# Graph attention and MLP: the last sums and the tail of the last half head move behind the first four value tiles of the MLP stage

## The chip, the core and the metric

The program runs on one core of a Trainium2 chip. The engines of the core are TensorE (PE, matmuls into the eight banks of PSUM), VectorE (DVE), ScalarE (ACT), GpSimd (POOL) and SyncE (SP, which issues transfers). Each runs its own queue of instructions in order and waits on semaphores. The metric is device time in microseconds (us), the median of the runs; the time before is 1099.45.

## What is computed

Two residual layers of graph attention on x of 2048 rows (nodes) by 512, with a dense 2048 x 2048 adjacency. The second has 8 heads of 64 columns, an ELU, and a four-layer MLP, 512 to 256 to 128 to 256 to 512:

```python
h = jnp.maximum(_layernorm(x, axis=-1), 0.0)
x = x + _L0_gnn_ref(h, adj, ...)
h = jnp.maximum(_layernorm(x, axis=-1), 0.0)
x = x + _L1_gnn_ref(h, adj, ...)

# _L1_gnn_ref
Wh = jnp.einsum('nf,hfd->hnd', x, W)
e = jax.nn.leaky_relu(e_src[:, :, None] + e_dst[:, None, :], ALPHA)
e = jnp.where(adj[None] > 0, e, NEG)
att = jax.nn.softmax(e, axis=-1)
h = jax.nn.elu(jnp.einsum('hnm,hmd->hnd', att, Wh))
enc = jnp.transpose(h, (1, 0, 2)).reshape(x.shape[0], -1)
out = jax.nn.relu(enc @ W1.T + b1)
out = jax.nn.relu(out @ W2.T + b2)
out = jax.nn.relu(out @ W3.T + b3)
out = out @ W4.T + b4
```

## The kernel before

The program is a row of blocks, one after another: a first transform, the attention of layer 0, a middle transform, the attention of layer 1 (`attention` with 8 heads and `UNITS` = 2), and the MLP (`mlp`). Every block ends with a barrier: each engine branches to the end, drains, and none goes on to the next block until all five have arrived. The branches of the attention's end have line 171.

**Attention.** The 2048 query rows are taken in two halves per head; a half is 8 tiles of 128 rows, in two groups of 4 tiles, each group in four banks of PSUM (group 0 in banks 0 to 3, group 1 in banks 4 to 7). PE sums a group over all source tiles with bf16 matmuls (L624, L625); three partial columns a value and two variants of the weights stand side by side, so that `drain` (L403, its instruction at L418) adds them up into `sums` with one TENSOR_REDUCE per group. The steps behind it are in `normalise` and `elu`: times the ratio, add, reciprocal of the denominator, blend with the mean of all rows for nodes without neighbours, Exp, min, max, and the head's 64 columns of the value tensor `v` are there. For the last half of the last head these steps don't fit into the attention, so at the block's end DVE does only the two drains (L555), waits for them (L557), and the block ends. The steps themselves, here called the tail, stand in `mlp` on `its`, the tiles 8 to 15 (L1510 to L1538), with Exp on ACT (L1480). They count on the semaphore `tail`.

**MLP.** The 16 tiles of `v` are taken in 4 chunks of `CT` = 4 tiles. All matmuls are float32r in three passes over a high and a low part (`split_matmul`, L46 to L48), so each operand has to be split. Per tile `enc`: PE turns it with four transposes into bank `it % 2` (L1550), ACT copies it to the high part (L1455), DVE takes the low part as the difference (L1488). Tile 2 and later wait until DVE has read the bank. Per chunk there are three hidden layers (`hidden`, n = 0, 1, 2, named layers 1, 2 and 3 here): PE's matmuls, ACT's relu into a full and a high part (L1467, two instructions a half), DVE's low part (L1494). They use banks 2 and 3, bank 4, and banks 6 and 5. The fourth layer (`fourth`) is per tile and adds onto x, which lies in the memory of `mask` and is loaded by SP at the stage's start; the result is stored from there. Weights are split in five pieces `weights(k)`: high on ACT (L1470), low on DVE (L1506).

`schedule` sets the order in all three engines: layer 1 of chunk c, tiles 0 and 1 of chunk c+1 with the fourth layer of chunk c-1 between, layer 2, tiles 2 and 3, layer 3. Ahead of it stands a head of its own for tiles 0 to 3. On PE this head starts with 8 filler matmuls (`keep_warm`, L657, on a constant, result unused), and after each tile come 3 more. On DVE the tail's steps stand among the splits: in the order of the code weights 0, ratio, tile 0, add, tile 1, weights 1, reciprocal, mean product, small product, tiles 2 and 3, product, add, weights 2 to 4, min, max. PE's tile 8 is the first that needs the last head's columns of the tail (`v_ready`).

Of the kernel before, what the change touches and what calls it, by code (L numbers as in the profile page):

```python
# [11 lines left out]
ALU = mybir.AluOpType  # L12
ACT = mybir.ActivationFunctionType
AX = mybir.AxisListType
# [4 lines left out]
NT = N // P  # L19
# [32 lines left out]
def attention(nc, tag, H, D, UNITS, m_chunks, dve_tiles, first_dve_tiles, mask, v, sc, small, g, s_rows, s1_rows, t_buf, u_buf, s1,  # L52
# [15 lines left out]
    D1 = D + 1  # L68
# [102 lines left out]
    with nc.Block() as block:  # L171
# [119 lines left out]
        def _(dve):  # L291
# [256 lines left out]
            if mean is None:  # L548
                dve.wait_ge(scaled_by_pool, H - 1)
                for group in range(2):  # L550
                    drain(H - 1, 0, group, 1)
                normalise(PAIRS - 1, 1, part=0)
            else:
                elu(PAIRS - 1, 1, part=0)
                for group in range(2):  # L555
                    drain(UNITS * H - 1, 1, group, 1)
                dve.wait_ge(group_free, NG * UNITS * H + NG)  # L557

        @block.tensor
        def _(pe):  # L560
# [818 lines left out]
def mlp(nc, tag, x, x2_dram, out, raw_14, raw_23, wT, b4, v, enc_parts, o, o_parts, sums, ratio, mean, e_col, one_minus_e, ident, ps, sem):  # L1379
# [50 lines left out]
    def run(enc, hidden, fourth):  # L1430
        chunk = lambda f: lambda c, n: f(c, n) if 0 <= c < NT // CT else None
        for c in range(NT // CT + 1):
            schedule(c, chunk(lambda a, n: enc(CT * a + n)), chunk(hidden), chunk(lambda a, n: fourth(CT * a + n)))

    with nc.Block() as block:  # L1435
# [13 lines left out]
        @block.scalar  # L1449
        def _(act):  # L1450
            def enc(it):
                act.wait_ge(turned, it + 1)
                if it >= 8 and it % CT == 0:
                    act.wait_ge(layer[0], 2 * (it // CT - 1))
                act.activation(enc_parts[0][:, it // CT % 2, :, rows(it % CT)],  # L1455
                               ps[:, it % 2, :].rearrange("p (k i) -> p k i", i=P), ACT.Copy).then_inc(enc_high, 1)

            def hidden(c, n):
                for h in range(HALVES[n]):
                    act.wait_ge(layer[n], HALVES[n] * c + h + 1)  # L1460
                    if c:
                        act.wait_ge(low[n], HALVES[n] * (c - 1) + h + 1)
                        if h == 0:
                            act.wait_ge(*((layer[1], c), (layer[2], 2 * c), (l4, CT * c))[n])
                    bias = b_col[:, BIAS[n] + h:BIAS[n] + h + 1]
                    for to in (o[n], o_parts[n][0]):
                        act.activation(to[:, h, :], ps[:, BANK[n][h], :], ACT.Relu, bias=bias).then_inc(high[n], 1)  # L1467

            def weights(k):
                act.activation(wH[:, rows(k, F)], raw[k], ACT.Copy).then_inc(w_high, 1)  # L1470

            weights(0)
            enc(0)
            weights(1)
            for it in range(1, CT):
                enc(it)
            for k in range(2, 5):
                weights(k)
            act.wait_ge(tail, 7)
            act.activation(sums[:, its, D1 + 1:2 * D1], sums[:, its, 0:D], ACT.Exp).then_inc(exp_ready, 1)  # L1480
            run(enc, hidden, lambda it: None)

        @block.vector
        def _(dve):
            def enc(it):
                dve.wait_ge(enc_high, it + 1)
                at = (slice(None), it // CT % 2, slice(None), rows(it % CT))
                nc.vector.tensor_tensor(enc_parts[1][at], ps[:, it % 2, :].rearrange("p (k i) -> p k i", i=P),  # L1488
                                        enc_parts[0][at].bitcast(fp32), ALU.subtract).then_inc(enc_low, 1)

            def hidden(c, n):
                for h in range(HALVES[n]):
                    dve.wait_ge(high[n], 2 * (HALVES[n] * c + h + 1))
                    nc.vector.tensor_tensor(o_parts[n][1][:, h, :], o[n][:, h, :], o_parts[n][0][:, h, :].bitcast(fp32),  # L1494
                                            ALU.subtract).then_inc(low[n], 1)

            def fourth(it):
                dve.wait_ge(x_loaded[it // CT], 16)
                nc.vector.tensor_tensor(x[:, it, :], x[:, it, :], b4[:, :], ALU.add).then_inc(xb_ready, 1)  # L1499
                dve.wait_ge(l4, it + 1)  # L1500
                dve.wait_ge(xb_ready, it + 1)
                nc.vector.tensor_tensor(x[:, it, :], ps[:, BANK4[it % 2], :], x[:, it, :], ALU.add).then_inc(y_ready, 1)  # L1502

            def weights(k):
                dve.wait_ge(w_high, k + 1)
                nc.vector.tensor_tensor(wL[:, rows(k, F)], raw[k], wH[:, rows(k, F)].bitcast(fp32),  # L1506
                                        ALU.subtract).then_inc(w_low, 1)

            weights(0)
            nc.vector.tensor_tensor(sums[:, its, D1:2 * D1], sums[:, its, D1:2 * D1],  # L1510
                                    ratio[:, its, LAST:H].to_broadcast([P, nt, D1]), ALU.mult).then_inc(tail, 1)
            enc(0)
            dve.wait_ge(tail, 1)
            nc.vector.tensor_tensor(sums[:, its, 0:D1], sums[:, its, 0:D1], sums[:, its, D1:2 * D1], ALU.add).then_inc(tail, 1)  # L1514
            enc(1)
            weights(1)
            dve.wait_ge(tail, 2)
            nc.vector.reciprocal(sums[:, its, D1:D1 + 1], sums[:, its, D:D1]).then_inc(tail, 1)
            nc.vector.tensor_tensor(sums[:, its, D1 + 1:2 * D1],  # L1519
                                    mean[:, LAST * D:H * D].unsqueeze(1).to_broadcast([P, nt, D]),  # L1520
                                    e_col[:, its].unsqueeze(2).to_broadcast([P, nt, D]), ALU.mult).then_inc(tail, 1)
            dve.wait_ge(tail, 4)
            nc.vector.tensor_tensor(sums[:, its, D1:D1 + 1], sums[:, its, D1:D1 + 1],
                                    one_minus_e[:, its].unsqueeze(2), ALU.mult).then_inc(tail, 1)
            enc(2)
            enc(3)
            dve.wait_ge(tail, 5)
            nc.vector.tensor_tensor(sums[:, its, 0:D], sums[:, its, 0:D],
                                    sums[:, its, D1:D1 + 1].to_broadcast([P, nt, D]), ALU.mult).then_inc(tail, 1)
            dve.wait_ge(tail, 6)  # L1530
            nc.vector.tensor_tensor(sums[:, its, 0:D], sums[:, its, 0:D], sums[:, its, D1 + 1:2 * D1], ALU.add).then_inc(tail, 1)
            for k in range(2, 5):
                weights(k)
            dve.wait_ge(exp_ready, 1)
            nc.vector.tensor_scalar(sums[:, its, D1 + 1:2 * D1], sums[:, its, D1 + 1:2 * D1], 1.0, -1.0, ALU.min,
                                    ALU.add).then_inc(tail, 1)
            dve.wait_ge(tail, 8)
            nc.vector.tensor_tensor(v[:, its, LAST * D:H * D], sums[:, its, 0:D], sums[:, its, D1 + 1:2 * D1],  # L1538
                                    ALU.max).then_inc(v_ready, 1)
            run(enc, hidden, fourth)  # L1540

        @block.tensor
        def _(pe):
# [9 lines left out]
            def hidden(c, n):  # L1553
                if n == 0:
                    pe.wait_ge(enc_low, CT * (c + 1))
                else:
                    pe.wait_ge(low[n - 1], HALVES[n - 1] * (c + 1))
                if c == 0:
                    pe.wait_ge(w_low, (2, 3, 3)[n])
                for h in range(HALVES[n]):  # L1560
                    if c:
                        pe.wait_ge(high[n], 2 * (HALVES[n] * (c - 1) + h + 1))
                    if n == 2 and h == 1 and c:
                        pe.wait_ge(y_ready, CT * c - 1)
                    left = ([w_at(W1 + 256 * k + P * h, P) for k in range(KT)], [w_at(W2 + P * k, P) for k in range(2)],
                            [w_at(W3 + P * h, P)])[n]
                    right = ([(enc_parts[0][:, c % 2, k, :], enc_parts[1][:, c % 2, k, :]) for k in range(KT)] if n == 0
                             else [(o_parts[n - 1][0][:, k, :], o_parts[n - 1][1][:, k, :])
                                   for k in range(HALVES[n - 1])])
                    split_matmul(nc, ps[:, BANK[n][h], :], left, right).then_inc(layer[n], 1)  # L1570
# [12 lines left out]
                              for k in range(2)],  # L1583
                             [w_at(W4 + 512 * k, F) for k in range(2)]).then_inc(l4, 1)

            keep_warm(nc, ps[:, 7, :], ident, 8)
            for it in range(CT):
                enc(it)
                keep_warm(nc, ps[:, 7, :], ident, 3)
            run(enc, hidden, fourth)  # L1590


# [128 lines left out]
```

## Time and profile before

| | us |
|---|---|
| median of 3 runs | 1099.45 |
| lowest, highest | 1099.19, 1102.37 |
| the profiled execution | 1099.81 |
| its span | 1097.8 |
| PE busy | 1055.2 (96%) |
| DVE busy | 939.4 (86%) |
| ACT busy | 801.8 (73%) |

The span is from the first to the last event of the trace, and the time of the execution lies 2.0 us above it. The last PE matmul of attention ends at about 1015.7; the MLP stage takes the 80 us behind it. A timeline row has the start, the duration, the engine, the line, what it writes and reads, and in brackets how long the engine had stood idle before and what released it. Rows that the profiler merged have a count. A keep_warm or a plain f32 matmul has two records (a pass each), a transpose one.

### The profile page before, as it was taken

To read this page: it belongs to the slowest core of one execution; us is meant where nothing else is said; L and a number is where in the kernel's file an instruction comes from. 1 tells how busy PE (TensorE), PEld (TensorE's weight loads), DVE (VectorE), ACT (ScalarE), POOL (GpSimd) and SP (SyncE) were. 2 spreads that over 40 slices of the span, in tenths; PEclk is the share of its full clock that TensorE was granted. 3 is DMA by queue.
4 is the path that set the end of the run, shared out by engine and by line. 5 is a ranking of instruction groups with operands and counts; after the bars stand their busy time and mean duration, and the time that the engine had idled before them with its cause. 6 is when DMAs were issued, how large, how long until landed. Compare 5 with 4: busy or idle time off the path is not lost. (4 is left out here: it accounts for less than half of the span.)

```text
span 1097.8 us, 32163 instructions
## 1 busy us (share of the span) xinstructions
PE 1055.2 (96%) x14176; PEld 1024.4 (93%) x14176; DVE 939.4 (86%) x1116; ACT 801.8 (73%) x734; POOL 86.3 (8%) x108
## 2 busy tenths in 40 slices
PE   8998999999999999999799979999999999999797
PEld 8888999999999999999699979999999999999685
DVE  4867999999999999996887758898898898986666
ACT  3665999999999999992333359696786967862553
POOL 1100011111111111100022310000000000000000
PEclk8998999999999999999999999999999999999999
DMA  9844111111111111101222110010101101000412
GB/s 355 317 174 159 43 41 42 41 41 41 41 49 67 45 41 41 41 2 32 69 85 78 58 42 11 29 40 1 40 4 37 39 2 39 20 21 20 153 58 96
DMA packets 20799, 70.19 MB, mean 64 GB/s; under 512 B 1856, under 2 KB 2496, under 8 KB 15680
## 3 DMA queue, kind: packets, MB, share of 16 engines
q1 hardware_dynamic: 20000, 67.12, 16.9%
q8 instruction: 112, 1.84, 0.7%
q10 hardware_dynamic: 672, 1.11, 0.3%
q14 instruction: 15, 0.12, 0.0%
HBM read 59.64 MB, written 8.59 MB: 62 GB/s over the span
## 5 line engine op out<-in xcount | busy, mean ns | idle before, releaser
L624 PE MATMUL ps<-a0parts,a0t_buf 128*128 128x99 bf16 (+1 forms) x4096 | 402.2, 213 | 5.1 <-DVE sums L418 2.1
L269 ACT ACTIVATE a0t_buf<-s,a0shift 128x2048 int8<-128x2048 f32 x206 | 391.9, 1989 | 2.7 <-ACT a0shift L252 2.5
L624 PEld LDWEIGHTS ps<-a0parts,a0t_buf 128*128 128x128 fp8e4 x4096 | 379.1, 96 | 7.4 <-issue 7.4
L624 PE MATMUL ps<-a1parts,a1t_buf 128*128 128x195 bf16 x2048 | 362.0, 250 | 3.8 <-issue 3.8
L625 PE MATMUL ps<-a1parts,a1u_buf 128*128 128x195 bf16 x2048 | 362.0, 249 | 0.0
L625 PE MATMUL ps<-a0parts,a0u_buf 128*128 128x99 bf16 x3584 | 332.4, 207 | 0.0
L625 PEld LDWEIGHTS ps<-a0parts,a0u_buf 128*128 128x128 fp8e4 x3584 | 329.9, 96 | 0.0
L269 ACT ACTIVATE a1t_buf<-s,a1shift 128x1024 int8<-128x1024 f32 x253 | 264.7, 1135 | 1.3 <-ACT a1shift L255 1.2
L624 PEld LDWEIGHTS ps<-a1parts,a1t_buf 128*128 128x128 fp8e4 x2048 | 197.0, 96 | 4.1 <-issue 4.1
L625 PEld LDWEIGHTS ps<-a1parts,a1u_buf 128*128 128x128 fp8e4 x2048 | 196.8, 96 | 0.0
L385 DVE TENSOR_TENSOR a0t_buf<-a0t_buf,mask 128x2048 uint16<-128x2048 uint16 x128 | 155.3, 1214 | 1.6 <-ACT a0t_buf L269 0.6
L418 DVE TENSOR_REDUCE sums<-ps 128x264 f32<-128x792 f32 (+1 forms) x94 | 113.8, 1249 | 39.4 <-PE ps L625 39.2
L385 DVE TENSOR_TENSOR a1t_buf<-a1t_buf,mask 128x2048 uint16<-128x2048 uint16 x64 | 78.1, 1220 | 4.1 <-ACT a1t_buf L269 3.2
L399 DVE TENSOR_TENSOR a1u_buf<-a1t_buf,mask 128x2048 uint16<-128x2048 uint16 x64 | 78.3, 1224 | 1.9
L396 DVE TENSOR_SCALAR a0u_buf<-a0t_buf 128x2048 uint16<-128x2048 uint16 x112 | 77.5, 692 | 2.2
L625 PE MATMUL ps<-a0parts,mask 128*128 128x99 bf16 x512 | 70.9, 207 | 0.0
L243 ACT ACTIVATE sums<-sums 128x1024 f32<-128x1024 f32 (+1 forms) x8 | 8.1, 1007 | 79.2 <-DVE sums L464 79.2
L362 DVE TENSOR_SCALAR a0t_buf<-s,a0shift 128x2048 uint8<-128x2048 f32 x50 | 64.0, 1281 | 0.0
L625 PEld LDWEIGHTS ps<-a0parts,mask 128*128 128x128 fp8e4 x512 | 48.9, 95 | 0.0
L1467 ACT ACTIVATE p_o<-ps,s 128x512 f32<-128x512 f32 (+1 forms) x40 | 24.9, 687 | 24.6 <-PE ps L48 24.6
L657 PE MATMUL ps<-ident 128*128 128x128 f32 x244 | 35.6, 311 | 6.5 <-PEq L171 2.4
L657 PEld LDWEIGHTS ps<-ident 128*128 128x128 f32 x244 | 34.2, 226 | 7.2 <-issue 5.6
(191 smaller groups left out, 1348.1 us busy)
## 6 DMA issues: line engine op xcount, KB each, us to landing
s<-s_rows SPq DMA_DIRECT2D x22, 1024.0 KB, 4.8
t_adj<-in_adj_t SPq DMA_DIRECT2D x16, 1024.0 KB, 6.2
t_xs<-in_x SPq DMA_DIRECT2D x16, 256.0 KB, 3.9
m_xs<-in_x SPq DMA_DIRECT2D x16, 256.0 KB, 2.8
x<-m_xs SPq DMA_DIRECT2D x16, 256.0 KB, 2.0
mask<-x SPq DMA_DIRECT2D x4, 1024.0 KB, 9.4
out<-mask SPq DMA_DIRECT2D x8, 512.0 KB, 2.8
t_wt<-in_wt_seq ACTq DMA_DIRECT2D x1, 1024.0 KB, 7.8
```

The source lines that it names most:

```text
L243: act.activation(sums[:, its, D1 + 1:2 * D1], sums[:, its, 0:D], ACT.Exp).then_inc(exp_ready, 1)
L269: act.activation(t_buf[:, half, jt, :].bitcast(i8), s1[:, b, half * QN:(half + 1) * QN], ACT.Sign if mean is not None else ACT.Identity, b ...
L362: nc.vector.tensor_scalar(t_buf[:, half, jt, :], s1[:, b, half * QN:(half + 1) * QN], shift[:, 1, b, jt:jt + 1], *how).then_inc(done, 1)
L385: nc.vector.tensor_tensor(t, t, mk, ALU.bitwise_and).then_inc(t_ready, 1)
L396: nc.vector.tensor_scalar(words(u_buf[:, half, at:at + CH, :]), words(t_buf[:, half, jts, :]), 1, 0x4040, ALU.logical_shift_right, ALU.bit ...
L399: nc.vector.tensor_tensor(words(u_buf[:, half, at:at + CH, :]), words(t_buf[:, half, jts, :]), words(mask[:, jts, half * QN:(half + 1) * QN]),
L418: nc.vector.tensor_reduce(sums_of(b)[:, it:it + 4, :].rearrange("p k (m d) -> p k m d", m=2), psum[:, 4 * g * TW:4 * (g + 1) * TW].rearran ...
L624: nc.tensor.matmul(out_t, t_tile, t_values, start=(jt == 0 and first_in_bank), stop=False)
L625: last = nc.tensor.matmul(psum[:, it * TW + W3:it * TW + 2 * W3], others, moving(b, slice(other_values, other_values + 1)), start=False, s ...
L657: nc.tensor.matmul(to[:, 0:P], ident[:, :], ident[:, :], start=True, stop=True)
L1467: act.activation(to[:, h, :], ps[:, BANK[n][h], :], ACT.Relu, bias=bias).then_inc(high[n], 1)
```

## The change

In `attention`, the second of the two last drains is dropped, and the block's last wait counts one less. In `mlp`:

- DVE does it instead, from banks 4 to 7, behind tiles 0 to 3 and weights 0 and 1. The tail's steps follow, with weights 2, 3 and 4 between the first of them. All come before layer 1 of chunk 0. Min and max come behind DVE's part of layer 2 of chunk 0.
- ACT's Exp comes behind its part of layer 1 of chunk 0 and waits for 8 on `tail`, since the reduction counts there as well.
- PE loses the 8 fillers at the head. The others go to bank 2 instead of 7. PE's layer 2 of chunk 0, the first to write one of banks 4 to 7, waits for the reduction.

```diff
@@ attention, vector
                 elu(PAIRS - 1, 1, part=0)
-                for group in range(2):
-                    drain(UNITS * H - 1, 1, group, 1)
-                dve.wait_ge(group_free, NG * UNITS * H + NG)
+                drain(UNITS * H - 1, 1, 0, 1)
+                dve.wait_ge(group_free, NG * UNITS * H + NG - 1)
@@ mlp, scalar
-            act.wait_ge(tail, 7)
-            act.activation(sums[:, its, D1 + 1:2 * D1], sums[:, its, 0:D], ACT.Exp).then_inc(exp_ready, 1)
-            run(enc, hidden, lambda it: None)
+            def hidden_and_tail(c, n):
+                hidden(c, n)
+                if (c, n) == (0, 0):
+                    act.wait_ge(tail, 8)
+                    act.activation(sums[:, its, D1 + 1:2 * D1], sums[:, its, 0:D], ACT.Exp).then_inc(exp_ready, 1)
+
+            run(enc, hidden_and_tail, lambda it: None)
@@ mlp, vector
             weights(0)
+            enc(0)
+            enc(1)
+            weights(1)
+            enc(2)
+            enc(3)
+            nc.vector.tensor_reduce(sums[:, NT - 4:NT, :].rearrange("p k (m d) -> p k m d", m=2),
+                                    ps[:, 4:8, 0:6 * D1].rearrange("p k (m c d) -> p k m d c", c=3, d=D1),
+                                    AX.X, ALU.add).then_inc(tail, 1)
+            weights(2)
+            dve.wait_ge(tail, 1)
...
+            def hidden_and_tail(c, n):
+                hidden(c, n)
+                if (c, n) == (0, 1):
+                    dve.wait_ge(exp_ready, 1)
+                    nc.vector.tensor_scalar(sums[:, its, D1 + 1:2 * D1], sums[:, its, D1 + 1:2 * D1], 1.0, -1.0, ALU.min,
+                                            ALU.add).then_inc(tail, 1)
+                    dve.wait_ge(tail, 9)
+                    nc.vector.tensor_tensor(v[:, its, LAST * D:H * D], sums[:, its, 0:D], sums[:, its, D1 + 1:2 * D1],
+                                            ALU.max).then_inc(v_ready, 1)
+
+            run(enc, hidden_and_tail, fourth)
@@ mlp, tensor
+                if c == 0 and n == 1:
+                    pe.wait_ge(tail, 1)
...
-            keep_warm(nc, ps[:, 7, :], ident, 8)
             for it in range(CT):
                 enc(it)
-                keep_warm(nc, ps[:, 7, :], ident, 3)
+                keep_warm(nc, ps[:, 2, :], ident, 3)
             run(enc, hidden, fourth)
```

DVE's queue from the last drains on, before. L1488 is a tile's low part, L1506 one of the weights, L1494 a hidden layer's low part.

```order
L418 TENSOR_REDUCE sums<-ps 128x520 [waits a1_group_done]
L171 UNCONDITIONAL_BRANCH [waits a1_group_free]
L1483 UNCONDITIONAL_BRANCH [waits barrier_Pool_Activation_PE_DVE_SP_release]
L1506 TENSOR_TENSOR p_wT<-s,p_wT 128x512 [waits p_w_high]
L1510 TENSOR_TENSOR sums<-sums,ratio 128x8x65
L1488 TENSOR_TENSOR p_enc<-ps,p_enc 128x4x128 [waits p_enc_high]
L1514 TENSOR_TENSOR sums<-sums 128x8x65 [waits p_tail]
L1488 TENSOR_TENSOR p_enc<-ps,p_enc 128x4x128 [waits p_enc_high]
L1506 TENSOR_TENSOR p_wT<-s,p_wT 128x512 [waits p_w_high]
L1518 RECIPROCAL sums<-sums 128x8 [waits p_tail]
L1519 TENSOR_TENSOR sums<-sc,e_col 128x8x64
L1523 TENSOR_TENSOR sums<-sums,one_minus_e 128x8 [waits p_tail]
```

The same stretch in the changed kernel, whose lines in `mlp` are 3 to 13 higher (L1491, L1509, L1497 are the three kinds).

```order
L171 UNCONDITIONAL_BRANCH [waits a1_group_free]
L1486 UNCONDITIONAL_BRANCH [waits barrier_Pool_Activation_PE_DVE_SP_release]
L1509 TENSOR_TENSOR p_wT<-s,p_wT 128x512 [waits p_w_high]
L1491 TENSOR_TENSOR p_enc<-ps,p_enc 128x4x128 [waits p_enc_high] x2
L1509 TENSOR_TENSOR p_wT<-s,p_wT 128x512 [waits p_w_high]
L1491 TENSOR_TENSOR p_enc<-ps,p_enc 128x4x128 [waits p_enc_high] x2
L1518 TENSOR_REDUCE sums<-ps 128x520
L1509 TENSOR_TENSOR p_wT<-s,p_wT 128x512 [waits p_w_high]
L1523 TENSOR_TENSOR sums<-sums,ratio 128x8x65 [waits p_tail]
L1509 TENSOR_TENSOR p_wT<-s,p_wT 128x512 [waits p_w_high]
L1527 TENSOR_TENSOR sums<-sums 128x8x65 [waits p_tail]
```

The reduction has gone from ahead of the barrier to behind the four tiles, and five tail steps that stood ahead of tiles 2 and 3 are behind them.

DVE in the changed kernel further on, from the product on to tiles 6 and 7.

```order
L1538 TENSOR_TENSOR sums<-sums 128x8x64 [waits p_tail]
L1541 TENSOR_TENSOR sums<-sums 128x8x64 [waits p_tail]
L1497 TENSOR_TENSOR p_o<-p_o 128x512 [waits p_high1] x2
L1491 TENSOR_TENSOR p_enc<-ps,p_enc 128x4x128 [waits p_enc_high] x2
L1497 TENSOR_TENSOR p_o<-p_o 128x512 [waits p_high2]
L1546 TENSOR_SCALAR sums<-sums 128x8x64 [waits p_exp_ready]
L1549 TENSOR_TENSOR v<-sums 128x8x64 [waits p_tail]
L1491 TENSOR_TENSOR p_enc<-ps,p_enc 128x4x128 [waits p_enc_high] x2
```

Min and max (L1546, L1549) stood ahead of layer 1's low halves and stand now ahead of tiles 6 and 7.

## Rows read from the trace of the kernel before

**Rows 1.** Chain that ended last, 1018 to 1028: start us, us, what

```profile
1022.22 0.61 ACT p_enc L1455
...
1026.24 1.20 DVE p_enc L1488 x2
```

**Rows 2.** Timeline of PE: start us, us, instruction, [idle before <- releaser]

```profile
1018.09 3.55 PE L657 MATMUL ps<-ident 128*128 128x128 f32 x16 [2.35 <-PEq L171]
1021.44 0.75 PE L1550 MATMUL ps<-ident,v 128*128 128x128 f32 x4
...
1022.69 0.60 PE L1550 MATMUL ps<-ident,v 128*128 128x128 f32 x4
1023.13 0.83 PE L657 MATMUL ps<-ident 128*128 128x128 f32 x6
1023.80 0.60 PE L1550 MATMUL ps<-ident,v 128*128 128x128 f32 x4
...
1027.48 0.50 PE L46 MATMUL ps<-p_enc,p_wT 128*128 128x512 f32 x1 [1.31 <-DVE p_enc L1488]
...
1033.06 1.03 PE L1550 MATMUL ps<-ident,v 128*128 128x128 f32 x8
1035.31 0.50 PE L46 MATMUL ps<-p_o,p_wT 128*128 128x512 f32 x1 [1.21 <-DVE p_o L1494]
...
1039.05 0.50 PE L46 MATMUL ps<-p_o,p_wT 128*128 128x512 f32 x1 [1.21 <-DVE p_o L1494]
...
1040.54 0.39 PE L46 MATMUL ps<-p_enc,p_wT 128*128 128x512 f32 x1
```

**Rows 3.** Timeline of DVE

```profile
1013.01 1.78 DVE L418 TENSOR_REDUCE sums<-ps 128x520 f32<-128x1560 f32 x1 [8.53 <-PE ps L625]
1015.77 1.78 DVE L418 TENSOR_REDUCE sums<-ps 128x520 f32<-128x1560 f32 x1 [0.97 <-PE ps L625]
...
1022.85 0.69 DVE L1488 TENSOR_TENSOR p_enc<-ps,p_enc 128x512 fp32r<-128x512 f32 x1 [2.82 <-ACT p_enc L1455]
1023.46 0.69 DVE L1514 TENSOR_TENSOR sums<-sums 128x520 f32<-128x520 f32 x1
...
1026.06 0.17 DVE L1523 TENSOR_TENSOR sums<-sums,one_minus_e 128x8 f32<-128x8 f32 x1
...
1028.06 0.69 DVE L1531 TENSOR_TENSOR sums<-sums 128x512 f32<-128x512 f32 x1
...
1030.48 0.42 DVE L1535 TENSOR_SCALAR sums<-sums 128x512 f32<-128x512 f32 x1
...
1034.56 0.69 DVE L1494 TENSOR_TENSOR p_o<-p_o 128x512 fp32r<-128x512 f32 x1 [2.03 <-ACT p_o L1467]
...
1038.30 0.69 DVE L1494 TENSOR_TENSOR p_o<-p_o 128x512 fp32r<-128x512 f32 x1 [1.85 <-ACT p_o L1467]
1038.91 1.28 DVE L1488 TENSOR_TENSOR p_enc<-ps,p_enc 128x512 fp32r<-128x512 f32 x2
```

**Rows 4.** Timeline of ACT

```profile
1028.79 0.63 ACT L1480 ACTIVATE sums<-sums 128x512 f32<-128x512 f32 x1 [1.09 <-DVE sums L1531]
...
1033.26 1.27 ACT L1467 ACTIVATE p_o<-ps,s 128x512 f32<-128x512 f32 x2 [1.46 <-PE ps L48]
```

**Rows 5.** Branch and drain at the attention's end (L171), 1000 to 1020: durations ns, starts us

```profile
L171 PEldq DRAIN  x1: 1778/1778/1778, 1014.0 to 1014.0; - x1
```

**Rows 6.** Timeline of PE at the end of the first attention

```profile
514.90 0.63 PE L1334 MATMUL ps<-ident,v 128*128 128x128 f32 x4 [0.30 <-PEq L171]
```

**Rows 7.** Stretches: length, PE, PEld, DVE, ACT, POOL busy, granted clock, DMA share, GB/s

```profile
72.00:74.00 2.00, 1.28 (x4) 0.62 (x5) 1.59 (x6) 0.00 (x0) 0.15 (x1) 0.71 0.00 0
1018.40:1018.60 0.20, 0.20 (x3) 0.20 (x2) 0.00 (x0) 0.20 (x1) 0.00 (x0) 0.50 0.00 0
1034.00:1037.00 3.00, 1.79 (x9) 1.38 (x9) 1.89 (x3) 1.50 (x3) 0.00 (x0) 1.00 0.00 0
```

**Rows 8.** Timeline of PE in the first transform

```profile
72.72 0.42 PE L664 MATMUL ps<-ident,sc 128*128 128x128 f32 x1 [1.86 <-DVE sc L915]
```

More of the change, by code:

```diff
@@ L1509, in _ @@
             weights(0)
+            enc(0)
[8 more added lines that the diff above has]
+            dve.wait_ge(tail, 1)
             nc.vector.tensor_tensor(sums[:, its, D1:2 * D1], sums[:, its, D1:2 * D1],
                                     ratio[:, its, LAST:H].to_broadcast([P, nt, D1]), ALU.mult).then_inc(tail, 1)
-            enc(0)
-            dve.wait_ge(tail, 1)
+            weights(3)
+            dve.wait_ge(tail, 2)
             nc.vector.tensor_tensor(sums[:, its, 0:D1], sums[:, its, 0:D1], sums[:, its, D1:2 * D1], ALU.add).then_inc(tail, 1)
-            enc(1)
-            weights(1)
-            dve.wait_ge(tail, 2)
+            weights(4)
+            dve.wait_ge(tail, 3)
             nc.vector.reciprocal(sums[:, its, D1:D1 + 1], sums[:, its, D:D1]).then_inc(tail, 1)
@@ L1521, in _ @@
                                     e_col[:, its].unsqueeze(2).to_broadcast([P, nt, D]), ALU.mult).then_inc(tail, 1)
-            dve.wait_ge(tail, 4)
+            dve.wait_ge(tail, 5)
             nc.vector.tensor_tensor(sums[:, its, D1:D1 + 1], sums[:, its, D1:D1 + 1],
                                     one_minus_e[:, its].unsqueeze(2), ALU.mult).then_inc(tail, 1)
-            enc(2)
-            enc(3)
-            dve.wait_ge(tail, 5)
+            dve.wait_ge(tail, 6)
             nc.vector.tensor_tensor(sums[:, its, 0:D], sums[:, its, 0:D],
                                     sums[:, its, D1:D1 + 1].to_broadcast([P, nt, D]), ALU.mult).then_inc(tail, 1)
-            dve.wait_ge(tail, 6)
+            dve.wait_ge(tail, 7)
             nc.vector.tensor_tensor(sums[:, its, 0:D], sums[:, its, 0:D], sums[:, its, D1 + 1:2 * D1], ALU.add).then_inc(tail, 1)
[L1532 to L1540, printed above, removed]
+            def hidden_and_tail(c, n):
[8 more added lines that the diff above has]
+            run(enc, hidden_and_tail, fourth)
         @block.tensor
```

## The prediction

> **What bounds the kernel now.** I read the chain that ended last first, and only its piece over the seam between the second attention and the last stage: it runs over the filler of TensorE (PE), then value tile 0 on ScalarE (ACT), then nine instructions of VectorE (DVE) in a row, the last two of them the low halves of value tiles 2 and 3, done at 1027.44, which the first matmul of the MLP at 1027.48 waits for [rows 1, 2]. So the head of the last stage is a latency chain through DVE's queue. PE's own timeline is next: it stands 2.35 us at the seam, then runs filler and transposes, stands 1.31 us until DVE has tile 3, and later 1.21 us twice, before hidden layer 2 and before layer 3 of chunk 0; layer 1 of chunk 1 starts at 1040.54 without a wait [rows 2]. From there each chunk repeats one rhythm led by PE, so a shift of that start moves the end by as much. The question is how much earlier 1040.54 comes.
>
> DVE's timeline says why the seam costs 2.35 us: the sums of group 0 run from 1013.01, those of group 1 only from 1015.77 to 1017.55 [rows 3], and the block ends when all engines have arrived. PE's own drain was over at 1014.0 + 1.78 = 1015.78 [rows 5]; it waited for DVE.
>
> **Seam.** The reduction of group 1, 1.78 us, leaves the attention block. DVE then arrives after group 0, at 1013.01 + 1.78 = 1014.79, and PE is last. What a seam costs when PE is last stands at the end of the first attention: PE's idle there is 0.30 us [rows 6]. Taking PE's last matmul at 1018.09 − 2.35 = 1015.74, the last stage starts at 1015.74 + 0.30 = 1016.04 in place of 1018.09: **2.05 us earlier**. The loads of x on SyncE's queue follow the same release, so they move with it, and are needed only by layer 4.
>
> **Filler.** The 8 dropped fillers are 16 records and hold PE from 1018.09 until its first transpose at 1021.44, 3.35 us. A group of 6 such records takes 0.67 us further on (1023.13 to 1023.80), 0.11 each, so at full clock 16 would take 1.79 us; the other 1.57 us are the clock, granted at 0.50 (1.2 GHz of 2.4) just there, after the 2.35 us gap [rows 2, 7]. With a gap of 0.30 us I expect 2.4 GHz throughout, as at the first seam, where four transposes took 0.63 us, the same as at full clock [rows 2, 6].
>
> **New head.** One transposed tile costs PE 0.44 us and its 3 fillers 0.67 us, 1.11 us a tile [rows 2]. ACT starts on a tile 0.03 us after its transposes, which take 0.60, and DVE 0.63 us after ACT (1022.22 to 1022.85) [rows 1 to 3]. Tile 3 therefore: PE at 1016.04 + 3 × 1.11 = 1019.37, ACT 1020.00, DVE 1020.63, done after 0.69 us at 1021.32, first MLP matmul 0.04 us later. On DVE tiles 0 to 3 and the splits of weights 0 and 1 ahead of it are six instructions of 0.61 us each in 4 us, with room, since nothing of the last half's steps is between them any more. So layer 1 of chunk 0 starts at **1021.4 instead of 1027.48, 6.1 us earlier**: 2.05 by the seam, 3.35 by the filler, and 0.7 because DVE doesn't run tail steps ahead of tiles 2 and 3.
>
> **What DVE has to do behind it.** Between tile 3 and the low half of hidden layer 1 there now stand the reduction and ten more. PE sees none of it unless it delays the low halves of layer 1. A plain 128x512 one costs 0.61 us when another follows it (1022.85 to 1023.46) [rows 3]. In order: reduction from 1021.24, 1.78 less 0.08 of overlap; split, ratio, split, add, split 5 × 0.61 = 3.05, so 1026.0; reciprocal 0.11; the mean product with the wait for its end about 0.7; the small product and its wait 0.20 (0.17 at 1026.06); then two of 0.69 of which each waits for the one ahead, 0.02 more. The last ends at **1028.4** [rows 3]. Layer 1's second half reaches DVE, from the start of its matmuls, after 1034.56 − 1027.48 = 7.08 us, so at 1028.48 now. But its first half, long ready, starts only at 1028.3 and takes 0.61: the second starts at 1028.9. **Late by 0.45 us.** The first matmul of layer 2 is at 1029.65 instead of 1035.31 [rows 2, 3].
>
> On ACT, Exp moves behind layer 1 and waits for the same end at 1028.4; ACT is busy with layer 1 until 1021.4 + (1033.26 + 1.27 − 1027.48) = 1028.45, so it waits for nothing, and pushes tiles 4 and 5 back by its 0.6 us. They are in DVE by 1030.9; PE needs them at 1031.1, after layer 2: hidden, with 0.2 us to spare [rows 3, 4].
>
> The last two steps of the tail (0.42 at 1030.48 and 0.03 to see its end, then 0.61) now stand between layer 2's low half and tiles 6 and 7, on DVE. Before: layer 2's low half at 1038.30, 2.99 us after its matmuls, and tiles 6, 7 done 0.61 + 1.28 later at 1040.19, with the matmul of chunk 1 at 1040.54 [rows 2, 3]. Now: low half at 1029.65 + 2.99 = 1032.64, the two steps 1.06, tiles done at 1032.64 + 0.61 + 1.06 + 1.28 = 1035.6, matmul of chunk 1 at 1035.65. PE by itself is there after the old distance 1040.54 − 1035.31 = 5.23 us, at 1034.88. **Late by another 0.77 us.**
>
> Sum: 6.1 − 0.45 − 0.77 = **4.9 us** earlier at chunk 1 (1035.65 against 1040.54), and nothing behind changes. The added waits of PE for the reduction (end 1023.0, needed at 1029.6) and of ACT for the tail cost nothing. The filler that is left writes a bank that PE alone owns at that time. The profiled execution took 1099.81 us around a span of 1097.8; its new value would be 1094.9, and its distance to the median of 1099.45 is 0.36, so the median comes to **1094.6**.
>
> A bound from both sides on what the trace doesn't show: the two late terms together lie between 0 (gain 6.1) and, if every one of the eleven DVE instructions ahead of layer 1 waited for its predecessor's full 0.69 us, 8 × 0.08 = 0.6 us more (gain 4.3). I take the worked order, since every wait has an instruction between it and what it waits for except the three counted.
>
> **Rivals.** (a) *One fall of the clock in the new head.* PE's longest gap in it is from 1021.4 + 5.58 + 1.04 = 1028.0 to 1029.65, 1.6 us, followed by 1.21 and 0.77. In the trace gaps of 1.21 left the clock at 1.00 (1034 to 1037), but one of 1.86 ended in a fall (0.71 over 72 to 74) [rows 7, 8]. Mine lies between. A fall costs what it cost here, 1.57 us: gain 3.3, median **1096.2**. What speaks for the clock holding is that eight transposes fill 1.04 us of the 2.7 between layers 1 and 2. The Trainium skill (TensorE: Matmul & The Clock Gate, Part 4: PE-mode transpose) holds that transposes don't count as PE activity; by that the stretch would be 2.7 us of rest, and the time 1096.2 rather than 1094.6. The rows speak against it: the same stretch of 2.25 us (1033.06 to 1035.31) (1.03 of transposes and an idle of 1.21) came twice with one short layer between, and the clock stayed at 1.00, where a real gap of 1.86 lost it [rows 2, 7, 8].
>
> (b) *Slower: the removed filler was what brought the clock back.* If PE stays at 1.2 GHz from the seam on, its work there costs double: 4.4 us of tiles and filler, 5.6 of layer 1, 1.5 each of layers 2 and 3, about 12 us more with some of it in gaps, so 7 us slower, **1106.5**. It decides from 4.9 us of full-clock work done at half clock on. Against it: the clock was lost after 2.35 us of idle, and that gap is now 0.30, and one loss here lasted for the filler and no longer.
>
> (c) *The late terms aren't there,* as DVE catches up in gaps I have counted full: **1093.4**.
>
> (d) *The seam doesn't shorten,* because with PE last the release also takes PE's own drain and branch (at the first seam filler ran ahead of it, here the attention's matmuls do; the drain of rows 5 ended 0.04 us after PE's last matmul, which speaks against it): gain 2.9, **1096.6**.
>
> **How the numbers follow.** Forecast 0.62, (a) 0.15, (b) 0.03, (c) 0.08, (d) 0.07, and 0.05 for smaller slips that land within 0.3% of before. That bound is 3.3 us, about what a measurement of this kernel can tell from no change: faster means under 1096.15. The forecast and (c) are faster, and (a) and (d), at the bound, split: faster 0.80, same 0.17, slower 0.03. The range from 1093.3 to 1097.0 takes in (a), (c) and (d) with the bound of 0.6 us.
>
> **What would show it.** In the changed profile: PE's idle at the seam about 0.3 us; clock 1.00 right behind; the first MLP matmul 5.6 us after PE's last attention matmul (11.7 before, 1015.74 to 1027.48); an idle of 1.6 us before layer 2 and one of about 0.7 before layer 1 of chunk 1, where none was; that one released by tile 7 on DVE. It is wrong if the clock falls again in these 20 us, if DVE ends the tail well after 1028.4, or if later chunks give back what the head gained.

## The result, and the profile after

| | before | after |
|---|---|---|
| median, timed side by side (13 runs each), us | 1097.38 | 1093.14 |
| lowest, highest | 1094.40, 1102.37 | 1090.96, 1099.20 |
| ratio of the two, 95% interval | | 0.9964 (0.9950 to 0.9979) |
| the profiled execution, its span | 1099.81, 1097.8 | 1090.96, 1089.0 |

The change makes the kernel faster by 0.36%, or 4.0 us (2.3 to 5.5). The forecast was 4.9 us, from 1099.45 to 1094.6. The three runs shown of before lie 2 us above that kernel's median over 13, so the absolute figures must not be compared: 1099.45 times the ratio is 1095.5.

The two profiled executions are 8.8 us apart, and most of that isn't the change's. The distances between fixed events show it. The last matmul of attention started at 1009.81 and took 0.25 us, so it ended at 1010.06; before it was 1015.74 [rows 2]. These 5.68 us lie in code that both kernels share. Two further profiles of the change, e3 and e12 below, have that end at 1015.63 and 1015.02, as late as before. From there to the first matmul of chunk 1 it is 19.93 us now and was 24.80. This distance is called the head from here on.

The busy times of the page barely differ (before, PE had 1055.2 and DVE 939.4). Of PE's 4.5 us less, 3.35 are the dropped filler [rows 2]. The rest wasn't traced to single instructions. The line of the page after:

```profile
PE 1050.7 (96%) x14160; PEld 1019.4 (94%) x14160; DVE 939.2 (86%) x1116; ACT 801.6 (74%) x734; POOL 86.2 (8%) x108
```

The timeline of PE after the change (columns as in rows 2), which answers to rows 2:

```profile
1009.81 0.25 PE L624 MATMUL ps<-a1parts,a1u_buf 128*128 128x195 bf16 x1
...
1010.38 0.63 PE L1562 MATMUL ps<-ident,v 128*128 128x128 f32 x4 [0.32 <-PEq L171]
1010.85 0.83 PE L656 MATMUL ps<-ident 128*128 128x128 f32 x6
1011.51 0.60 PE L1562 MATMUL ps<-ident,v 128*128 128x128 f32 x4
...
1015.74 0.50 PE L46 MATMUL ps<-p_enc,p_wT 128*128 128x512 f32 x1 [0.74 <-DVE p_enc L1491]
...
1021.32 1.03 PE L1562 MATMUL ps<-ident,v 128*128 128x128 f32 x8
...
1023.99 0.50 PE L46 MATMUL ps<-p_o,p_wT 128*128 128x512 f32 x1 [1.64 <-DVE p_o L1497]
...
1027.73 0.50 PE L46 MATMUL ps<-p_o,p_wT 128*128 128x512 f32 x1 [1.21 <-DVE p_o L1497]
...
1029.99 0.50 PE L46 MATMUL ps<-p_enc,p_wT 128*128 128x512 f32 x1 [0.61 <-DVE p_enc L1491]
...
1077.64 0.50 PE L46 MATMUL ps<-p_wT,p_o 128*128 128x512 f32 x1 [2.13 <-DVE p_o L1497]
...
1078.92 0.63 PE L47 MATMUL ps<-p_wT,p_o 128*128 128x512 f32 x1
1079.34 0.63 PE L48 MATMUL ps<-p_wT,p_o 128*128 128x512 f32 x1
```

PE's idle at the seam, the barrier between attention and MLP, is 0.32 in place of 2.35. Layer 1 starts 5.68 us after the last attention matmul (11.74 before), layer 2 8.25 behind it, layer 1 of chunk 1 another 6.00 behind that. The idles of 1.64 and 0.61 are the two places where PE waits longer than before.

DVE's timeline, which answers to rows 3:

```profile
1007.34 1.78 DVE L418 TENSOR_REDUCE sums<-ps 128x520 f32<-128x1560 f32 x1 [8.53 <-PE ps L624]
...
1015.00 0.69 DVE L1491 TENSOR_TENSOR p_enc<-ps,p_enc 128x512 fp32r<-128x512 f32 x1 [0.32 <-ACT p_enc L1454]
1015.60 1.77 DVE L1518 TENSOR_REDUCE sums<-ps 128x520 f32<-128x1560 f32 x1
...
1022.04 0.69 DVE L1541 TENSOR_TENSOR sums<-sums 128x512 f32<-128x512 f32 x1
1022.65 1.29 DVE L1497 TENSOR_TENSOR p_o<-p_o 128x512 fp32r<-128x512 f32 x2
...
1026.99 0.69 DVE L1497 TENSOR_TENSOR p_o<-p_o 128x512 fp32r<-128x512 f32 x1 [1.78 <-ACT p_o L1466]
1027.60 0.42 DVE L1546 TENSOR_SCALAR sums<-sums 128x512 f32<-128x512 f32 x1
1028.05 0.69 DVE L1549 TENSOR_TENSOR v<-sums 128x512 f32<-128x512 f32 x1
1028.66 1.28 DVE L1491 TENSOR_TENSOR p_enc<-ps,p_enc 128x512 fp32r<-128x512 f32 x2
```

The moved reduction takes 1.77 us, as it did ahead of the barrier. The tail's last step (L1541) ends at 1022.73, and both low halves of layer 1 (L1497 x2) come only then. Min and max stand ahead of tiles 6 and 7, which end at 1029.94, 0.05 before PE's matmul at 1029.99.

The stretches of PE (columns as in rows 7) show the clock in the head and at the stage's end:

```profile
1010.00:1013.00 3.00, 2.68 (x25) 2.65 (x25) 1.57 (x3) 2.33 (x4) 0.00 (x0) 1.00 0.53 96
1020.00:1025.00 5.00, 3.36 (x19) 2.70 (x18) 4.90 (x10) 2.92 (x6) 0.00 (x0) 1.00 0.66 244
1025.00:1030.00 5.00, 3.18 (x18) 2.18 (x16) 3.13 (x6) 3.50 (x7) 0.00 (x0) 1.00 0.00 0
1078.00:1080.00 2.00, 2.00 (x7) 1.57 (x6) 0.18 (x1) 0.00 (x0) 0.00 (x0) 0.59 0.06 23
```

Before, the same place of the stage's end, 47.5 us behind the start of chunk 1, had the full clock:

```profile
1088.00:1090.00 2.00, 1.95 (x9) 1.63 (x10) 0.87 (x2) 0.00 (x0) 0.00 (x0) 1.00 0.27 100
```

Ahead of the last 24 matmuls PE stands 2.13 us in either kernel. In the profile of the changed one the clock falls behind that gap, from 1.00 to a mean of 0.59 between 1078 and 1080: a matmul of the fourth layer starts 0.42 us after the one ahead (1078.92 to 1079.34) in place of 0.23. From the first of the 24 to the end of the span it takes 11.36 us instead of 9.75. This distance is called the end from here on.

### The profile page after: what moved, and what is told of

Its sections match the earlier page's. It is cut to its first block and busy times, and to the rows that moved or that the text cites. A ratio compares the mean times of both kernels' runs of the same rounds, so it can differ in the third digit from the quotient of the medians.

```text
span 1089.0 us, 32131 instructions
## 1 busy us (share of the span) xinstructions
PE 1050.7 (96%) x14160; PEld 1019.4 (94%) x14160; DVE 939.2 (86%) x1116; ACT 801.6 (74%) x734; POOL 86.2 (8%) x108
## 3 DMA queue, kind: packets, MB, share of 16 engines
q8 instruction: 112, 1.84, 0.7%
## 5 line engine op out<-in xcount | busy, mean ns | idle before, releaser
L298 DVE TENSOR_TENSOR a0parts<-a0parts 128x1056 f32<-128x1056 f32 (+3 forms) x36 | 40.7, 1130 | 0.2
L146 POOL TENSOR_TENSOR v<-sums 128x512 f32<-128x512 f32 x14 | 14.9, 1064 | 311.3 <-DVE a0u_buf L396 311.3
```

Source lines behind the costliest of these rows:

```text
L146: return engine.tensor_tensor(v[:, its, hs], own[:, its, 0:D], own[:, its, D1:D1 + 1].to_broadcast([P, its.stop - its.start, D]), ALU.mult)
L298: return nc.vector.tensor_tensor(w[:, :, :, c, :], w[:, :, :, c - 1, :], w.bitcast(bf16)[:, :, :, c - 1, 1::2], ALU.subtract)
```

## The experiments

The theory to test is that the gain is the shorter head, and that the head is the sum of the prediction's terms. Two other mechanisms stand against it: rival (b), that the filler brings the clock back behind the seam, and one that the profile after added, that the end gives something back. In all runs the head and the end are read off the timeline of PE. The ratios are to before, timed side by side with each kernel.

**The parts alone.** e1 is before with the reduction alone moved, to the first place of DVE's queue in the MLP; the filler (now in bank 2) and the tail's order stay, and PE's layer 2 waits for the reduction as in the change. The other waits on `tail` count one more and are left out here:

```diff
-                for group in range(2):
-                    drain(UNITS * H - 1, 1, group, 1)
+                drain(UNITS * H - 1, 1, 0, 1)
...
+            nc.vector.tensor_reduce(sums[:, NT - 4:NT, :].rearrange("p k (m d) -> p k m d", m=2),
+                                    ps[:, 4:8, 0:6 * D1].rearrange("p k (m c d) -> p k m d c", c=3, d=D1),
+                                    AX.X, ALU.add).then_inc(tail, 1)
             weights(0)
+            dve.wait_ge(tail, 1)
```

> The kernel before, with only the second group's reduction moved out of the attention block to the first place of DVE's queue in the MLP; filler and tail stay as they were. Measured by the head length: from the end of PE's last attention matmul to the first matmul of layer 1 of chunk 1, 24.80 us before and 19.93 in the changed kernel. My theory: the idle at the seam is 0.30 us instead of 2.35, so the clock doesn't fall and 16 filler records take 1.79 us instead of 3.35; layer 1 of chunk 0 starts 0.30 + 1.79 + 0.63 + 0.63 + 4.63 = 7.98 us after the last attention matmul and the head is 21.04 us long, 3.8 shorter. Rival (the release costs what the drain of PE and the branches cost, whoever comes last): idle about 2 us, head over 23. Time: 2 to 3.8 us under before, as executions of before in which the clock holds already lack 1.57 of it.

PE at the seam of e1 and at layer 1 (timeline):

```profile
1013.66 2.02 PE L656 MATMUL ps<-ident 128*128 128x128 f32 x16 [0.32 <-PEq L171]
1015.52 0.60 PE L1553 MATMUL ps<-ident,v 128*128 128x128 f32 x4
...
1021.41 0.50 PE L46 MATMUL ps<-p_enc,p_wT 128*128 128x512 f32 x1 [1.31 <-DVE p_enc L1487]
```

e2 is before without the 8 fillers and nothing else:

```diff
-            keep_warm(nc, ps[:, 7, :], ident, 8)
             for it in range(CT):
```

> The kernel before with only the 8 fillers at the head dropped; both reductions stay in the attention block. My theory: idle at the seam stays 2.35 us. If the clock falls behind it, the tiles run at half clock for about 3.4 us and the head is about 22.5 us; if it holds, DVE's queue (weights 0, ratio, tile 0, add, tile 1 and so on, no longer waiting for PE) bounds it at 21.9. Rival (the filler brings the clock back, without it the head stays at half clock): transposes of four tiles, layers 1 to 3 at half clock, head over 30 us. Time: 2 to 3 us under before by mine, 5 over by the rival.

The timeline of PE in e2, from the seam to layer 1:

```profile
1014.78 0.63 PE L1550 MATMUL ps<-ident,v 128*128 128x128 f32 x4 [2.35 <-PEq L171]
...
1016.16 1.06 PE L1550 MATMUL ps<-ident,v 128*128 128x128 f32 x4
...
1021.78 0.50 PE L46 MATMUL ps<-p_enc,p_wT 128*128 128x512 f32 x1 [0.74 <-DVE p_enc L1488]
```

In e1 the idle is 0.32 and the filler runs at full clock: 16 records in 1.86 us, where the worked value was 1.79 and before took 3.35. The head is 21.14. In e2 the gap of 2.35 is there, the clock falls behind it (four transposes take 1.06 instead of 0.60), and it is back before layer 1, which runs as in before. The head is 22.43. So the 8 fillers weren't what brought the clock back, and rival (b) is refuted: the tiles' transposes and the 3 filler matmuls behind each were enough in this profile. Times: e1 1094.88 (12 runs), ratio 0.9973 (0.9957 to 0.9989); e2 1095.40 (12 runs), 0.9981 (0.9963 to 1.0000).

e3 is the change once more, timed beside e1 and e2; e9 is the change with the 8 fillers back:

```diff
+            keep_warm(nc, ps[:, 2, :], ident, 8)
             for it in range(CT):
```

> The changed kernel as it is, once more. My theory: the head is 19.93 us again, within 0.05, since nothing in it depends on the execution as long as the clock holds, with idles of 0.3, 0.74, 1.64, 1.21 and 0.61; the time up to the last attention matmul differs by whole falls of the clock in the transforms. Rival: part of the 8.8 us between the two profiled spans belongs to the change, and the last attention matmul ends near 1010 again.

> The changed kernel with the 8 fillers put back at the head (into bank 2), nothing else. My theory: with an idle of 0.3 us at the seam there is no fall, 16 records take 1.79 us, everything behind moves by that: head 19.93 + 1.79 = 21.7 us. Then the filler's removal is worth 1.8 us in this kernel, and the 3.35 us that it stood for in the first profile of the kernel before was 1.57 of clock. Rival (the filler is hidden behind the release or the loads of weights): head 19.9.

e9 at the seam, at layer 1 and at chunk 1 (timeline of PE):

```profile
1015.47 2.02 PE L656 MATMUL ps<-ident 128*128 128x128 f32 x16 [0.32 <-PEq L171]
...
1022.67 0.50 PE L46 MATMUL ps<-p_enc,p_wT 128*128 128x512 f32 x1 [0.74 <-DVE p_enc L1491]
...
1036.92 0.50 PE L46 MATMUL ps<-p_enc,p_wT 128*128 128x512 f32 x1 [0.60 <-DVE p_enc L1491]
```

e3 has a head of 19.95 and 1094.93 (12 runs), ratio 0.9974 (0.9957 to 0.9991). e9's last attention matmul ends at 1015.15, so its head is 21.77: the filler costs 1.84 at full clock (21.77 − 19.93), where 1.79 was worked out. Up to layer 1, e9 and e1 differ only in the order of DVE's and ACT's queues. Layer 1 comes 7.52 us after the last attention matmul in e9 and 8.07 in e1 (whose last one ends at 1013.34), so the tail steps ahead of tiles 2 and 3 cost 0.55.

**Was it the late terms?** e4 takes them away: weights 3 and 4 go behind tile 5 and min and max behind tile 7 on DVE, Exp behind tile 5 on ACT.

```diff
-            weights(3)
             dve.wait_ge(tail, 2)
...
-            weights(4)
...
-                if (c, n) == (0, 1):
+                if it == 5:
+                    weights(3)
+                    weights(4)
+                if it == 7:
                     dve.wait_ge(exp_ready, 1)
```

> The changed kernel with the two late terms taken away: on DVE weights 3 and 4 go from between the tail's steps to behind tile 5, min and max from ahead of tile 6 to behind tile 7; on ACT Exp goes behind tile 5. My theory, that DVE's queue is what makes layer 2 late by 0.45 and layer 1 of chunk 1 late by 0.6 to 0.8: layer 2 starts 7.83 us after layer 1 instead of 8.25, chunk 1 without an idle, head 18.9 us, 1.05 shorter than 19.93. Rival (PE's own pace or ACT bounds these two): head 19.9 as before. Time 1 us under the changed kernel, within the spread of executions.

e4's timeline of PE at layers 1, 2 and 3 of chunk 0 and layer 1 of chunk 1:

```profile
1019.52 0.50 PE L46 MATMUL ps<-p_enc,p_wT 128*128 128x512 f32 x1 [0.74 <-DVE p_enc L1491]
...
1027.34 0.50 PE L46 MATMUL ps<-p_o,p_wT 128*128 128x512 f32 x1 [1.21 <-DVE p_o L1497]
...
1031.10 0.50 PE L46 MATMUL ps<-p_o,p_wT 128*128 128x512 f32 x1 [1.21 <-DVE p_o L1497]
...
1032.60 0.39 PE L46 MATMUL ps<-p_enc,p_wT 128*128 128x512 f32 x1
```

Layer 2 comes 7.82 after layer 1 (8.25 in the change) and chunk 1 5.26 after layer 2 (6.00), without an idle. The two late terms were thus 0.43 and 0.74, and the prediction had 0.45 and 0.77. The head is 18.76. The time is 1093.43 (12 runs), ratio to before 0.9955 (0.9937 to 0.9973): the best ratio of all kernels here, though its interval overlaps the change's.

**What the clock makes of the same gap.** Four more executions of before, e5, e6, e10 and e11, and a third of the change, e12, each profiled:

> The kernel before, one more profile. The question is how often its head meets the fall of the clock. My theory: the fall behind the 2.35 us gap is a matter of the execution, not of the program: the head is 24.80 us where the clock falls and about 23.2 where it holds (filler from seam to first transpose 3.35 or 1.8 us). Rival: it is fixed, every execution has it, the head is 24.80 again.

> The kernel before, a further profile, same question and same numbers: head 24.80 us with a fall of the clock at the seam, about 23.2 without one.

> The kernel before, a further profile. Of three so far two have the fall at the seam (heads 24.80, 24.69) and one not (23.21), and none has one behind the 2.13 us gap near the end, where all six profiles of other kernels without a filler there have one. If both are matters of the execution: head 24.7 to 24.8 or 23.2 again, and by chance some fall at the end gap (last 24 matmuls' start to the span's end 11.4 us in place of 9.7). Rival: something in the change makes that late fall, so before never has it.

> The kernel before, the fifth profile, same question: head 24.8 or 23.2; from the start of the last 24 matmuls to the span's end 9.7 us without a fall at the gap of 2.13 us, 11.4 with one.

> The changed kernel, third profile and more timed executions. Head 19.9 us again. From the start of the last 24 matmuls to the end 11.4 us if the late fall belongs to the change, 9.7 in some executions if it is chance. Averages so far 1094.1 over 25 executions against 1097.5 of before: I expect 1093.5 to 1094.7 here.

The first instruction of PE behind the seam in e5 and its layer 1, then the first instruction in e6 (timelines), the same kernel:

```profile
1014.30 2.02 PE L657 MATMUL ps<-ident 128*128 128x128 f32 x16 [2.35 <-PEq L171]
...
1022.06 0.50 PE L46 MATMUL ps<-p_enc,p_wT 128*128 128x512 f32 x1 [1.31 <-DVE p_enc L1488]
```

```profile
1016.55 2.87 PE L657 MATMUL ps<-ident 128*128 128x128 f32 x16 [2.36 <-PEq L171]
```

After the same idle the filler takes 2.02 us in one execution and 2.87 (3.55 in the first profile [rows 2]) in the other. e5's stretch right behind the seam had the full clock:

```profile
1014.00:1016.00 2.00, 1.70 (x15) 1.73 (x16) 1.06 (x2) 0.63 (x1) 0.00 (x0) 1.00 0.37 27
```

| profile | head, us | fall at the seam | end, us | fall at the end |
|---|---|---|---|---|
| before | 24.80 | yes | 9.75 | no |
| e5 before | 23.21 | no | 9.73 | no |
| e6 before | 24.71 | yes | 9.77 | no |
| e10 before | 24.82 | yes | 9.81 | no |
| e11 before | 24.82 | yes | 9.80 | no |
| after | 19.93 | no | 11.36 | yes |
| e3 after | 19.95 | no | 11.28 | yes |
| e12 after | 19.94 | no | 11.3 | yes |
| e1 seam alone | 21.14 | no | 11.2 | yes |
| e2 filler alone | 22.43 | yes | 11.3 | yes |
| e4 tuned | 18.76 | no | 11.21 | yes |
| e7 transposes as filler (below) | 19.89 | no | 11.33 | yes |
| e8 tuned, filler in the gap (below) | 18.76 | no | 9.74 | no |
| e9 filler back | 21.77 | no | 9.75 | no |

e12's time is 1093.31 (12 runs), ratio 0.9958 (0.9939 to 0.9976). The clock also differs between executions elsewhere. The last attention matmul of before, behind code that no kernel here changes, ended between 1011.94 (e5) and 1016.18 (e11). The first transform shows a part of it, first in the profile after, then in e11 (stretches, columns as in rows 7):

```profile
8.00:20.00 12.00, 10.99 (x93) 10.85 (x94) 7.03 (x15) 5.67 (x10) 1.10 (x2) 1.00 1.04 415
72.00:80.00 8.00, 7.47 (x58) 6.77 (x57) 6.63 (x8) 4.81 (x9) 0.00 (x0) 1.00 0.00 0
86.00:100.00 14.00, 12.50 (x133) 12.15 (x132) 11.11 (x19) 7.63 (x8) 1.19 (x2) 0.88 0.56 198
```

```profile
8.00:20.00 12.00, 10.48 (x64) 10.49 (x65) 5.72 (x12) 4.86 (x7) 0.55 (x1) 0.72 1.03 415
72.00:80.00 8.00, 6.82 (x38) 5.61 (x39) 4.96 (x10) 3.67 (x7) 0.55 (x1) 0.79 0.00 0
86.00:100.00 14.00, 11.27 (x85) 10.69 (x84) 8.97 (x17) 7.31 (x11) 1.19 (x2) 0.76 0.11 19
```

The profile after got through 58 matmul records where e11 got through 38.

**Filler in the gap at the end.** If the fall at the end costs about 1.5 us in most executions, filler inside the gap should win it back. e8 is e4 with 8 fillers behind PE's last matmul of layer 3:

```diff
+            def hidden_and_filler(c, n):
+                hidden(c, n)
+                if (c, n) == (NT // CT - 1, 2):
+                    keep_warm(nc, ps[:, 2, :], ident, 8)
```

> The kernel with the two late terms gone (label e4_tuned), and 8 fillers, 1.8 us at full clock, behind PE's last layer 3 matmul, inside the 2.13 us in which PE waits for DVE before the last four tiles of layer 4. Five of six profiles so far show the clock fall right behind that gap. My theory: with the gap filled but for 0.3 us it doesn't fall, and from the start of the last 24 matmuls to the end of the span it takes about 9.7 us, as in the first profile of the kernel before (1088.05 to 1097.8), instead of about 11.4; head 18.8 again; time 1.3 us under e4_tuned on average. Rival: the fall has another cause, or the filler delays the matmuls behind it: no gain or a loss.

The end of the stage in e8 (timeline of PE, and a stretch), then the stretch of e4:

```profile
1078.97 1.95 PE L656 MATMUL ps<-ident 128*128 128x128 f32 x16
...
1081.26 0.50 PE L46 MATMUL ps<-p_wT,p_o 128*128 128x512 f32 x1 [0.35 <-DVE p_o L1497]
```

```profile
1081.20:1084.00 2.80, 2.74 (x12) 2.28 (x13) 1.66 (x4) 0.00 (x0) 0.00 (x0) 1.00 0.20 75
```

```profile
1079.70:1083.00 3.30, 2.91 (x7) 2.33 (x8) 0.94 (x2) 0.00 (x0) 0.00 (x0) 0.54 0.27 100
```

In the profiles it does what it should: an idle of 0.35, clock 1.00, an end of 9.74 us. In the times it doesn't show: 1093.18 (12 runs), ratio 0.9958 (0.9940 to 0.9975), against 1093.43 and 0.9955 of e4. The means are 1092.95 ± 1.2 and 1092.70 ± 1.3, from two separate comparisons, so the 1.3 us expected lie at the edge of what these runs tell apart. Whether the filler wins less than its profile shows, or chance covered it, stays open.

**Do transposes hold the clock?** The prediction weighed a rule of the Trainium skill on that. e7 is the change with the fillers between the tiles made of transposes, so that PE does nothing but transposes until layer 1:

```diff
                 enc(it)
-                keep_warm(nc, ps[:, 2, :], ident, 3)
+                for _ in range(6):
+                    nc.tensor.transpose(ps[:, 2, 0:P], ident[:, :], ident[:, :])
```

> The changed kernel with the filler behind each tile of the head made of transposes (six f32 transposes for three f32 matmuls, the same 0.67 us), so that PE does nothing but transposes for 4.4 us between the attention and layer 1. If transposes count as activity, as I read the rows: clock 1.00 throughout, head 19.9 us. If they don't (the skill's rule): the clock falls within the head, tiles at half clock for 3.4 us, head 20.8 to 21.6, granted clock near 0.5 over some 3 us between the last attention matmul and layer 2.

e7's stretch from the seam to layer 1 (columns as in rows 7):

```profile
1017.40:1022.00 4.60, 4.56 (x40) 4.35 (x40) 3.23 (x5) 3.55 (x7) 0.00 (x0) 1.00 0.78 216
```

Through 4.6 us of transposes alone, and over the idle of 0.76 behind them, the clock is at 1.00, and the head is 19.89, as with matmuls (19.93). This is one profile. Its end had the fall (11.33), and the one execution took 1098.03.

## Why the prediction was right, and where it was wrong

**The head came as worked out.** Predicted against measured: the seam's idle 0.30, 0.32; layer 1 behind the last attention matmul 5.66, 5.68; layer 2 behind it 8.25, 8.25; chunk 1 behind that 6.00, 6.00. The head got 4.87 us shorter in the profiles compared first, against 4.9. DVE's tail ended 12.67 us after the last attention matmul (1022.73), and 12.66 was worked out (1028.4). The parts confirm it. e1 without the late terms gained 3.66 and e2 2.37 (24.80 less 21.14 and 22.43). Together that is 6.03, and the clock's part is in it once, since e2 keeps its fall. e4, which has both and no late terms, gained 24.80 − 18.76 = 6.04, where 6.1 was worked out.

The way up to layer 1 got 11.74 − 5.68 = 6.06 us shorter, and the runs split it into four steps, each between two kernels or executions. Without the fall it is 10.12 (e5 against before): 1.62 for the clock. With the reduction moved it is 8.07 (e1 against e5): 2.05 for the seam. With DVE's new order it is 7.52 (e9 against e1): 0.55. Without the filler it is 5.68 (the change against e9): 1.84.

**Two terms were mis-sized.** DVE's order was put at 0.7 and is worth 0.55: the first tile's transposes behind the filler were still slow in before (0.58 us from 1021.44 to 1022.02, where a tile takes 0.44 [rows 2]), so this part belongs to the clock. And the step took the clock's part as always there. Of five profiles of before, four had the fall and e5 had not. Between executions without it, the head's gain is 23.21 − 19.94 = 3.27; on average the clock's part is worth about 1.57 × 4/5, or 1.3 (an estimate from five profiles).

**The step that failed is "nothing behind changes".** The prediction took the time behind the start of chunk 1 as the same in both kernels. The work there is, but the clock isn't. Behind the gap of 2.13 us ahead of the last 24 matmuls it fell in three of three profiles of the change and in none of five of before, at about 1.54 us each (11.31 less 9.77). The averages over the profiles: head and end 24.47 + 9.77 = 34.24 before, 19.94 + 11.31 = 31.25 after, a gain of 3.0. Between head and end it takes 47.51 us before and 47.64 now, so from the last attention matmul to the end of the span the average gain is 2.9. These 0.13 us come with the late term at chunk 1: e4 and e8, which haven't got it, take 47.49 and 47.51. The prediction had looked at PE's gaps up to chunk 1 for a fall and not at the widest one behind it. Why the fall goes with this kernel isn't shown, and the cause stays open: e1, e2, e4 and e7 have it as well, and e9 hasn't. The gap's place in time alone doesn't decide. The last 24 matmuls start at 1082.67 in e5 and the clock holds; they start at 1082.60 in e12 and it falls.

**The base was one execution and three runs.** The three runs shown of before were long ones for that kernel, and the profile shown had the fall at the seam, which most but not all have. Single executions of before lie between 1094.2 and 1103.1 (82 of them, over all comparisons, mean 1097.6 ± 0.5), those of the change between 1090.9 and 1099.2 (37, mean 1094.0 ± 0.7). The difference of the means is 3.7 ± 0.9. So the forecast's 4.9 lies inside the interval of the first comparison (2.3 to 5.5) with some luck: five profiles of before and three of the change make it 2.9.

Much of the spread goes with the clock. A straight line fitted to 160 executions of all kernels against the mean granted clock of each, with a step of its own for each kernel, has 0.74 ± 0.09 us more for each 0.001 less of clock, and leaves a standard deviation of 1.3 us where the kernels by themselves have 2.2. The steps of this line are estimates of the gain at equal clock, and can be set beside the heads:

| | gain at equal clock, from the times | gain of the head, at equal clock there |
|---|---|---|
| the change | 3.2 ± 0.5 | 3.27 (23.21 − 19.94) |
| e1 seam alone | 2.0 ± 0.8 | 2.07 (23.21 − 21.14) |
| e2 filler alone | 1.9 ± 0.8 | 2.39 (24.82 − 22.43, both with the fall) |
| e4 tuned | 4.5 ± 0.8 | 4.45 (23.21 − 18.76) |

So at equal clock the timed gain is that of the head, 3.3 us: 2.05 for the seam, 1.84 for the filler and 0.55 for DVE's order, less 1.17 of late terms. What falls of the clock each execution meets comes on top, in either direction. The 4.0 us of the first comparison lie between these 3.3 and the forecast's 4.9, and no run here tells 4.0 from 3.3.

**The rivals.** (a) didn't come: the clock held over the idle of 1.60 to 1.65 us ahead of layer 2 in all three profiles of the change, in e9 and in e7, at 1.00 each time. Its price of one fall did turn up, but at the end. The prediction's reading of transposes held: the clock stayed at 1.00 in e7 between the seam and layer 1. The Trainium skill (TensorE: Matmul & The Clock Gate, Part 4: PE-mode transpose) holds that transposes don't count as PE activity, and the trace of e7 disagrees, for f32 transposes. (b) is refuted by e2. (c) is refuted, by the idles of 1.64 and 0.61 and by e4. (d) is refuted by the 0.32. This row of the changed kernel's branch and drain at the attention's end shows PE's drain over at 1010.08, 0.02 after its last matmul:

```profile
L171 PEldq DRAIN  x1: 1778/1778/1778, 1008.3 to 1008.3; - x1
```

## What to carry to other kernels

A barrier at a stage's end makes every engine wait for the slowest. Here the work that only DVE owed could stand behind it, and filler cost PE its full 1.84 us once the gap ahead of it was gone. What is moved has then to be placed among the steps that feed the leading engine: two splits of weights ahead of layer 1's low halves and two tail steps ahead of tiles 6 and 7 cost this change 1.2 us, which e4 got back. A gain of a few us in a kernel whose executions spread over 8 is best read as the distance between two fixed events in several profiles, and one profile with a fall of the clock is no average.

## What the runs showed of the hardware

- One and the same idle loses the clock or doesn't: the 2.35 us at the seam in 5 of 6 profiles that have it (before, e6, e10, e11, e2; not e5), the 2.13 us ahead of the last matmuls in 7 of 13 that leave it unfilled. One fall costs 1.4 to 1.6 us at either place: heads of 24.71 to 24.82 against 23.21, ends of 11.19 to 11.36 against 9.77.
- Idles of 0.6 to 1.65 us in the head of the MLP left the clock at 1.00 in every profile.
- Executions of one program differ by 7 to 8 us without a difference in its work, and the longer ones mostly had the lower clock: 1088.42 (mean granted clock 0.996) to 1095.8 (0.989) for e4, and 1090.96 (0.994) to 1099.20 (0.986) for the change.
- Transposes alone held the full clock for 4.6 us between the seam and layer 1 in e7 (one profile).
- The barrier between two blocks cost PE 0.32 us of idle in every kernel where PE arrived last; where DVE did, PE started 18.09 − 17.55 = 0.54 us after DVE's end [rows 2, 3].
